# An RNN step on TensorE: one of the two transpositions of the new state moves ahead of the even weight rounds

## The edit

The transposition of half B of step t-1 (`tpB`) is issued after the seeds of step t and before its even rounds; before, it came after the even rounds. TensorE's wait for tanh A of t-1 stands at the head of the step and its wait for tanh B of t-1 ahead of the seeds of `zB`. ScalarE waits in addition, from the third step on, for the transposition that last read the half of `hsp` that it is about to write. The matmuls, their shapes and the number of them are the same.

```diff
+                    def transp(t, tp_, hofs, s_done):
+                        par = t % 2
                         for j in range(4):
-                            ti = te.matmul(out=tpB[par][32 * j:32 * j + 32, 0:4],
-                                           lhsT=hsp[:, par * 256 + 128 + 32 * j: par * 256 + 128 + 32 * j + 32],
+                            ti = te.matmul(out=tp_[par][32 * j:32 * j + 32, 0:4],
+                                           lhsT=hsp[:, par * 256 + hofs + 32 * j: par * 256 + hofs + 32 * j + 32],
                                            rhs=sel_sb[:, :], start=True, stop=True,
                                            tile_position=(0, 32 * j))
-                        ti.then_inc(s_tr1, 1)
+                        ti.then_inc(s_done, 1)
...
                     for t in range(t_steps):
-                        par = t % 2
-                        blkofs = (t // 128) * D
-                        r = t % 128
-                        if t >= 2:
-                            te.wait_ge(s_th1, t - 1)
+                        te.wait_ge(s_th, t)
                         te.wait_ge(s_ev, t + 1)
...
+                        xi_seed(t, zA, 0)
+                        te.wait_ge(s_th1, t)
+                        xi_seed(t, zB, 128)
                         if t >= 1:
-                            transp_w1(t - 1)
+                            transp(t - 1, tpB, 128, s_tr1)
+                        z_rounds(t, zA, 0, evens, False, None)
+                        z_rounds(t, zB, 128, evens, False, None)
                         te.wait_ge(s_ev1, t + 1)
...
+                        z_rounds(t, zA, 0, odds, True, s_mm)
+                        z_rounds(t, zB, 128, odds, True, s_mm1)
                         te.wait_ge(s_th, t + 1)
...
+                        transp(t, tpA, 0, s_tr)
+                    te.wait_ge(s_th1, t_steps)
+                    transp(t_steps - 1, tpB, 128, s_tr1)
...
                         sc.wait_ge(s_mm, t + 1)
+                        if t >= 2:
+                            sc.wait_ge(s_tr, t - 1)
                         sc.activation(out=hsp[:, par * 256:par * 256 + 128],
                                       in_=zA[par][:, 0:128], func=AF.Tanh).then_inc(s_th, 1)
                         sc.wait_ge(s_mm1, t + 1)
+                        if t >= 2:
+                            sc.wait_ge(s_tr1, t - 1)
                         sc.activation(out=hsp[:, par * 256 + 128:par * 256 + 256],
                                       in_=zB[par][:, 0:128], func=AF.Tanh).then_inc(s_th1, 1)
```

More of the change, by code:

```diff
@@ L192, in _, with xi_seed @@
                 def _(te):
-                    halves = [(zA, 0), (zB, 128)]
-                    def transp_w1(t):
+                    def xi_seed(t, zb_, ofs):
+                        blkofs = (t // 128) * D
+                        r = t % 128
                         par = t % 2
-                        te.wait_ge(s_th1, t + 1)
+                        for g in range(4):
+                            te.matmul(out=zb_[par][32 * g:32 * g + 32, 0:128],
+                                      lhsT=bass.AP(id_sb, r, [[128, 128], [0, 32]]),
+                                      rhs=xi_stream[:, blkofs + 256 * g + ofs: blkofs + 256 * g + ofs + 128],
+                                      start=True, stop=False, tile_position=(0, 32 * g),
+                                      skip_group_check=True)
@@ new lines, in z_rounds @@
+                    def z_rounds(t, zb_, ofs, kcs, stop_last, s_done):
+                        par = t % 2
+                        mi = None
+                        for kc in kcs:
+                            for g in range(4):
+                                mi = te.matmul(out=zb_[par][32 * g:32 * g + 32, 0:128],
+                                               lhsT=bass.AP(hstat, par * 8 + COLOF(kc), [[16, 128], [0, 32]]),
+                                               rhs=whT16[:, kc * D + 256 * g + ofs: kc * D + 256 * g + ofs + 128],
+                                               start=False, stop=(stop_last and kc == kcs[-1]),
+                                               tile_position=(0, 32 * g), skip_group_check=True)
+                        if s_done is not None:
+                            mi.then_inc(s_done, 1)
@@ L201, in transp_w1 @@
                                            rhs=sel_sb[:, :], start=True, stop=True,
                                            tile_position=(0, 32 * j))
-                        ti.then_inc(s_tr1, 1)
+                        ti.then_inc(s_done, 1)
+                    evens = list(range(0, KC, 2))
+                    odds = list(range(1, KC, 2))
                     for t in range(t_steps):
-                        par = t % 2
-                        blkofs = (t // 128) * D
-                        r = t % 128
@@ L209, in _ @@
-                        if t >= 2:
-                            te.wait_ge(s_th1, t - 1)
-                        te.wait_ge(s_ev, t + 1)
[L212 to L226, removed]
+                        te.wait_ge(s_th, t)
@@ L227, in _ @@
+                        te.wait_ge(s_ev, t + 1)
+                        xi_seed(t, zA, 0)
+                        te.wait_ge(s_th1, t)
+                        xi_seed(t, zB, 128)
                         if t >= 1:
-                            transp_w1(t - 1)
+                            transp(t - 1, tpB, 128, s_tr1)
+                        z_rounds(t, zA, 0, evens, False, None)
+                        z_rounds(t, zB, 128, evens, False, None)
                         te.wait_ge(s_ev1, t + 1)
[L230 to L238, removed]
@@ L239, in _ @@
-                        te.wait_ge(s_th, t + 1)
[L240 to L246, removed]
+                        z_rounds(t, zA, 0, odds, True, s_mm)
```

## The program it belongs to

```python
def step(h, xt):                        # 2048 steps, D = H = 1024, one sequence a core
    h_new = jnp.tanh(xt + h @ Wh.T + bh)
    return (h_new, h_new)
xi = jnp.einsum('btd,hd->bth', x, Wi) + bi
x = _layernorm(x + hs)                  # hs: all the h_new
x = _layernorm(x + moe_ffn(x))          # 16 experts, top 4 of 2 groups, silu(g) * u
```

## Baseline

| | |
|---|---|
| time, median of 3 | 9849.56 us (9845.18 to 9854.0) |
| profiled execution, its own time | 9706.22 us |
| its span, slowest core | 9704.6 us |
| recurrence, first to last cast of A (L183) | 127.6 to 7647.9 us |
| busy of the span: PE, PEld, DVE, ACT | 6803.0, 4903.7, 1990.8, 1297.7 us |
| mean granted TensorE clock, per core | 0.579 to 0.585 |

### One profiled run, no edit

How to read it: one execution, slowest core, us unless ns; L and a number is a source line. 1 busy time by engine, 2 the same in 40 slices (tenths; PEclk the granted TensorE clock), 3 DMA queues, 4 the chain that set the end, 5 groups by cost and what they waited for, 6 DMA issues and landing times. The chain is left out here.

```text
span 9704.6 us, 378438 instructions; the slowest of 8 cores (9629.3 to 9704.6 us)
## 1 busy us (share of the span) xinstructions
PE 6803.0 (70%) x170612; PEld 4903.7 (51%) x170612; DVE 1990.8 (21%) x9625; ACT 1297.7 (13%) x4381; POOL 44.2 (0%) x56
## 2 busy tenths in 40 slices
PE   5666666666666666666666666666666449999984
PEld 3555555555555555555555555555555313333331
DVE  1111111111111111111111111111111354444445
ACT  0111111111111111111111111111111000000000
POOL 0000000000000000000000000000000000000000
PEclk7555555555555555555555555555555569999996
DMA  2000000000000000000000000000000112112110
GB/s 39 3 3 3 3 3 3 3 3 3 3 3 3 3 3 3 3 3 3 3 3 3 3 3 3 3 3 3 3 3 3 36 26 40 27 27 40 27 27 35
DMA packets 51106, 100.45 MB, mean 10 GB/s; under 512 B 2919, under 2 KB 36200, under 8 KB 47482
## 3 DMA queue, kind: packets, MB, share of 16 engines
q0 software_dynamic: 45888, 58.76, 4.1%
q1 hardware_dynamic: 3642, 17.48, 0.5%
HBM read 126.59 MB, written 8.39 MB: 14 GB/s over the span
## 5 line engine op out<-in xcount | busy, mean ns | idle before, releaser
L233 PE MATMUL zA<-whT,hstat 128*32 128x128 f16 x32768 | 1295.2, 305 | 1088.8 <-DVE buf_h L188 1087.6
L233 PEld LDWEIGHTS zA<-whT,hstat 128*32 128x32 f16 x32768 | 785.1, 126 | 1394.2 <-issue 1389.4
L253 ACT ACTIVATE hsp<-zA 128x128 f16<-128x128 f32 x2048 | 568.4, 278 | 6095.6 <-PE zA L233 6095.6
L233 PE MATMUL zB<-whT,hstat 128*32 128x128 f16 x32768 | 1368.5, 313 | 0.0
L222 PE MATMUL zB<-whT,hstat 128*32 128x128 f16 x32768 | 1367.3, 313 | 0.0
L222 PE MATMUL zA<-whT,hstat 128*32 128x128 f16 x32768 | 1366.5, 313 | 0.0
L214 PE MATMUL zA<-xi_stream,id_sb 128*32 128x128 f16 x8192 | 617.3, 282 | 1031.2 <-DVE buf_h L184 1027.6
L222 PEld LDWEIGHTS zB<-whT,hstat 128*32 128x32 f16 x32768 | 1031.8, 149 | 0.0
L233 PEld LDWEIGHTS zB<-whT,hstat 128*32 128x32 f16 x32768 | 1028.3, 149 | 0.0
L222 PEld LDWEIGHTS zA<-whT,hstat 128*32 128x32 f16 x32768 | 1023.8, 149 | 0.7
L183 DVE CAST hstat<-tpA 128x4 f16<-128x4 f32 x2048 | 332.2, 162 | 3352.1 <-PE tpA L241 3352.1
(11 more groups left out here) (123 smaller groups left out, 3180.4 us busy)
## 6 DMA issues: line engine op xcount, KB each, us to landing
wg<-gpT POOLq DMA_DIRECT2D x16, 1024.0 KB, 11.3
wu<-upT POOLq DMA_DIRECT2D x16, 1024.0 KB, 17.3
wd<-dpT POOLq DMA_DIRECT2D x16, 1024.0 KB, 21.8
xbuf<-x_fm SPq DMA_DIRECT2D x8, 1024.0 KB, 4.9
outT<-och SPq DMA_DIRECT2D x8, 1024.0 KB, 3.9
x<-x_fm POOLq DMA_DIRECT2D x1, 4096.0 KB, 34.9
wiT<-wiT POOLq DMA_DIRECT2D x1, 2048.0 KB, 46.9
whT<-whT POOLq DMA_DIRECT2D x1, 2048.0 KB, 56.3
```

Of the source, the lines that this page charges most:

```text
L233: mi = te.matmul(out=zb_[par][32 * g:32 * g + 32, 0:128], lhsT=bass.AP(hstat, par * 8 + COLOF(kc), [[16, 128], [0, 32]]), rhs=whT16[:, kc ...
L253: sc.activation(out=hsp[:, par * 256:par * 256 + 128], in_=zA[par][:, 0:128], func=AF.Tanh).then_inc(s_th, 1)
```

## Measured

Run time went down by 13.6%.

| | before | after |
|---|---|---|
| median of 10 runs each | 9781.96 us (9670.22 to 9860.48) | 8504.14 us (8333.33 to 8577.32) |
| ratio of the fast runs | | 0.8635, 95% interval 0.8568 to 0.8702 |
| span of the profiled execution, slowest core | 9704.6 us | 8331.7 us |
| recurrence, first to last cast of A, that core | 7520 us | 6215 us |
| the same on all 8 cores | 7518 to 7520 us | 6127 to 6215 us |

What follows compares the result with a forecast made beforehand. The prediction took TensorE's serial chain per step, with nothing overlapping it, as the bound. Per step 0.76 - 0.13 - 0.05 = 0.58 us goes, times 2048 is 1188 us, giving 8662 us; predicted 8660 us, range 8520 to 8780.

Steps and rivals of the forecast that it cites:

- this mechanism: Recurrence: B transposition issued ahead of the even rounds, 0.86 us long, just hides its 0.76 us round trip.
- the size of the move: Recurrence, ahead of the odd rounds: moving the B transposition saves 0.58 us a step, 1188 us over 2048 steps.
- the new waits: TensorE's earlier wait costs nothing; two ScalarE waits per step already met, the one ahead of tanh A 0 to 0.05 us.
- the clock: TensorE in the recurrence: expected to stay at the 1.2 GHz level, granted 0.50, adding nothing to the sum.
- 0.13 for the transposition itself: B transposition's own time left on TensorE, put at 0.1 to 0.24 us where it stood before.
- a slower first block of the odd rounds: Odd rounds no longer start with weights already loaded: some 0.05 us a step lost.
- slow case: Transposition between seeds and even rounds stalls TensorE as long as before, ScalarE waits 0.05 us each: 9950 us; slower given 0.02.
- rise for good: Fast rival: recurrence goes to 2.4 GHz for good, blocks shrink up to half, 0.8 us a step, about 7100 us; 7%.

## Looking back

### Why the prediction was wrong

**What made the kernel faster.** The main cause is the place of the B transposition. Moved ahead of the even rounds, its cast and copy on VectorE run under these rounds, and where TensorE idled 1088 us ahead of the odd rounds, it idles 73 us ahead of all A blocks, even and odd. With that move alone, and every wait as before, the kernel took 0.845 of the time before (0.838 to 0.852), and a step at 1.2 GHz fell from 3.627 to 2.936 us. With everything else of the change but the move, it was slightly slower, ratio 1.013 (1.007 to 1.020). The forecast had this mechanism and this direction right.

**The step that failed: the size of the move.** The forecast was 8660 us, at least 8520; measured were 8504 us. As a ratio the forecast was 0.879 (8660 / 9849.56), measured 0.8635. What failed is the gain of the move, forecast at 0.58 us a step (0.76 less 0.13 less 0.05) and measured at 0.69. Two further terms had entered the sum as nothing: the new waits and the clock. The ledger per step of the recurrence, on the slowest core after:

```
                                   forecast    measured
move of the transposition          -0.58       -0.69     3.627 -> 2.936 with the move alone
new waits on TensorE and ScalarE    0 to 0.05  +0.07     3.627 -> 3.701 with the waits alone
bursts of 2.4 GHz less new stalls   0          -0.02     what is left
sum                                -0.58       -0.64     3.674 -> 3.036, means
```

Times 2047 intervals, -0.638 us makes -1306 us, against 1188 us forecast. That the total came this close is partly luck: 0.11 us a step too little for the move (225 us) and 0.07 us too little for the waits (150 us) have opposite signs. Some of the distance between 8660 and 8504 us is not in the reasoning at all: the forecast started from 9849.56 us, the median of three runs before, and ten runs give 9781.96 us, 68 us less.

**Why the move was sized too small.** It was put at 0.76 us less 0.13 for the transposition itself and less 0.05 for a slower first block of the odd rounds. The transposition holds TensorE for only 0.07 us: with the move alone it started at 135.37 and the even rounds at 135.44. The 0.13 was a choice between 0.1 and 0.24 us, and the 0.24, its duration in the profile, is not a holding time: the next block starts while it runs. That also settles the forecast's slow case, 9950 us, in which it would have held TensorE as long as before the odd rounds. And the 0.05 us were counted though nothing is lost there: the first block behind a small transposition takes 0.38 us instead of 0.43, so the short block has only moved from the odd to the even rounds. 0.76 - 0.07 = 0.69, as measured.

**"Already met, so free" was wrong for the waits.** A ScalarE wait for something done long ago still put 0.05 us between the last odd round and tanh A: 0.40 us in place of 0.35. The forecast named 0 to 0.05 us and summed with 0. A wait of TensorE set between the two seeds moved them from 0.06 to 0.13 us apart. Together they cost 0.074 us in a step without a stall, some 150 us; with the waits added and the old order kept, the recurrence took 139 us more. Without them, by the run that made the move alone, it is 109 us (core 0) to 186 us (core 3) shorter than with the whole change.

**The clock did neither of the two things the forecast allowed.** It was to stay at 1.2 GHz, or to rise for good with 7% chance and a time of about 7100 us. It rose in bursts, which make 20 to 35% of the recurrence on the eight cores. That TensorE's own work brings them, and not the order, is shown by the kernel before with matmuls put into its idle time: the same order, the same 3.627 us at 1.2 GHz, and a mean granted clock of 0.69, where the kernel before stayed at 0.50. With 0.206 us more delay in the step of the kernel after, every burst vanished. The Trainium skill, "TensorE: Matmul & The Clock Gate", Part 1, gives two states of the gate, 4/8 and 8/8, for idle and for busy times; the recurrence of the kernel after shows just these, 0.50 and 1.00.

**Why the bursts bring so little.** Two things eat them. In a burst the four blocks of matmuls take half the time, yet the fastest step is 2.57 us against 3.007, only 0.44 us shorter. The even rounds no longer cover cast and copy: from the start of their last block to the odd rounds it is 0.47 us (311.34 to 311.81), where it is 0.42 us at half the clock (3005.82 to 3006.24). The second thing is stalls in mid-block, which grow: at 1.2 GHz mean less median step went from 0.047 us before to 0.097 us after. An estimate for core 6: some 450 steps in bursts (0.20 of 6215 us, at 2.751 us each), 0.44 us shorter, would give 200 us; the stalls, counted below, cost 155 us more than before; some 45 us are left, the -0.02 us a step of the ledger. With the clock held down by a delay on VectorE, the loss beyond the delay itself was 30 to 100 us.

**What stays open.** No run changed what the stalls depend on, so their cause is not proven, but the traces show where they stand. Take each weight load that started over 0.1 us later than is usual at its place in a block, between 200 and 6000 us. Together these were 41 us late before (core 4), 196 us after (core 6) and 406 us in the kernel before with its idle time filled (core 0). Count all of TensorE's records, weight loads, matmuls and waits: in every one of these traces the late loads stand 256 records apart or a multiple of it, within two records. The page's queue "instruction" moved 1380 packets of 16.4 kB (22.61 MB / 1380), and the kernel has 256 times as many TensorE records (353298 / 1380); with the filling matmuls there were 256 packets more, 1636. In the kernel after, 90% of the late loads started 1.24 to 1.72 us after such a packet had landed, while the packets come 4.8 us apart. So TensorE stalls where one instruction packet ends and the next begins; that a late supply is the reason is the likely reading, and is argued. The Trainium skill, "Runtime: NRT & Kernel Launch", Instruction fetch mechanics, says that instructions are refilled in blocks of 16 KiB, which agrees with that packet, and calls the cost mostly hidden; here, if this is the cause, it is not. Nor was it tried what exactly lets the clock rise.

### What to carry to other kernels

In a serial chain, issue the small operation whose result crosses to another engine and back first, and put independent work behind it: what matters is that the work covers the round trip, at each clock level that may occur. Here 0.76 us of transposition, cast and copy went under 0.88 us (3005.36 to 3006.24) at 1.2 GHz, and stuck out at 2.4 GHz. Price an added operation by how much later the next one starts (0.07 us here), not by its own duration (0.24 us), and do not price an added wait on the chain at zero because it was met long ago: one cost 0.05 us here. When a change removes idle time from TensorE, allow for a clock that rises part of the time, and find out what would then be exposed.

### What the runs showed of the hardware

- A wait of ScalarE that was already met delayed the following activation by 0.05 us (0.40 against 0.35 us from the last block to tanh A).
- Four 32-column transpositions of 128x4, listed with 0.24 us, moved the next block by 0.07 us at a granted clock of 0.50.
- The granted clock can alternate between 0.50 and 1.00 through a whole stage of equal steps: never above 0.50 with steps of 3.63 and 3.21 us, in bursts with the same matmuls in steps of 3.01 us (mean 0.60 to 0.67) and 2.94 us (0.67 to 0.69).
- The time that went into stalls that the profile calls "issue" differed much from run to run. Between 200 and 6000 us, weight loads were late by 41 us in all before and by 38 us with the delay on VectorE (core 6), where the clock stayed at 0.50. They were late by 196 to 298 us after (cores 6 and 0), 356 us with the move alone and 406 us with the idle time filled (core 0), where it rose in bursts. A single stall held TensorE idle for up to 1.9 us in the filled kernel.
- All these late loads stand at multiples of 256 TensorE records from one another, as many as there are for each 16.4 kB packet of the queue "instruction".
